# x and Wk by column halves, G half by half, and an earlier place for the copies of x2's transposes

### Which function is being tuned?

```python
def attention(x, Wq, Wk, Wv, Wo):              # x: (8, 2048, 2048), one batch item per core
    q = jnp.einsum('bse,ef->bsf', x, Wq)
    k = jnp.einsum('bse,ef->bsf', x, Wk)
    v = jnp.einsum('bse,ef->bsf', x, Wv)
    qT, kT, vT = (jnp.swapaxes(a, 1, 2) for a in (q, k, v))
    w = jax.nn.softmax(jnp.einsum('bes,bfs->bef', qT, kT) / np.sqrt(64), axis=-1)
    o = jnp.swapaxes(jnp.einsum('bef,bfs->bes', w, vT), 1, 2)
    return jnp.einsum('bse,ef->bsf', o, Wo)

def ffn(x, w1, b1, w2, b2):                    # w1, w2 made ternary
    h = jax.nn.gelu(jnp.einsum('bsd,fd->bsf', x, absmean_quant(w1)) + b1, approximate=False)
    return jnp.einsum('bsf,df->bsd', h, absmean_quant(w2)) + b2

x = layernorm(x + attention(x, Wq, Wk, Wv, Wo))
x = layernorm(x + ffn(x, w1, b1, w2, b2))
```

### What does the change do?

It has two parts. First, the ring brings the left column halves of all of x's tiles, then the right halves, and the same for Wk. G is made accordingly: with the left halves rows 0 to 3 of its blocks in columns 0 to 1023, with the right halves rows 8 to 11 in columns 1024 to 2047, each in all eight PSUM banks as the tiles come; the rest follows in six units of four banks. ScalarE's copies out and the semaphore counts go with it, and T's left half waits for the left halves of Wk alone. Second, in the LayerNorm loop ScalarE's `x2T_out(m - 2)` goes from behind the activation that writes x2 of block m to in front of the wait for block m's variance.

```diff
--- before.py
+++ after.py
@@ -31,28 +31,17 @@
 NJ = 8
 
 
-G_UNITS = [[0], [1], [2], [3], [4, 12], [5, 13], [6, 14], [7, 15], [8, 9], [10, 11]]
-
-
-def g_pieces(u):
-
-    out, bank = [], 0
-    for r in G_UNITS[u]:
-        for c in range(r // 4, 4):
-            lo = max(c * 512, r * P)
-            out.append((r, bank, lo, (c + 1) * 512 - lo))
-            bank += 1
-    return out
+
+
 
 
 def ring_keys():
 
     keys = []
     st = 0
-    for s in range(nE):
-        keys += [("x", s, 0), ("x", s, 1)]
-    for k in range(nE):
-        keys += [("wk", k, 0), ("wk", k, 1)]
+    for kind in ("x", "wk"):
+        for h in range(2):
+            keys += [(kind, s, h) for s in range(nE)]
     for m in range(nE):
         for _ in range(5):
             keys.append(("st", st, 0)); st += 1
@@ -291,12 +280,12 @@
         @blk.tensor
         def _(t):
 
-            def g_unit(s, u):
-                for r, b, lo, w in g_pieces(u):
-                    bb = (u % 2) * 4 + b
-                    mm = t.matmul(bank(bb, 1, 512 - w), xb[:, s * E + r * P:s * E + r * P + P],
-                                  xb[:, s * E + lo:s * E + lo + w], start=(s == 0), stop=(s == nE - 1))
-                return mm
+            def g_piece(s, r, b, c):
+
+                lo = max(c * 512, r * P)
+                w = (c + 1) * 512 - lo
+                return t.matmul(bank(b, 1, 512 - w), xb[:, s * E + r * P:s * E + r * P + P],
+                                xb[:, s * E + lo:s * E + lo + w], start=(s == 0), stop=(s == nE - 1))
 
             def g_transposes(m, dst):
                 for j in range(m + 1, nE):
@@ -304,21 +293,29 @@
                                      gmat[:, m * E + j * P:m * E + j * P + P], ident[:])
                 mm.then_inc(t_tr, 1)
 
-            for s in range(nE):
-                released(t, ("x", s, 0))
-                released(t, ("x", s, 1))
-                mm0 = g_unit(s, 0)
-                mm1 = g_unit(s, 1)
-                if s == nE - 1:
-                    mm0.then_inc(t_g, 1)
-                    mm1.then_inc(t_g, 1)
-            for u in range(2, 10):
-                t.wait_ge(a_g, u - 1)
+            for h in range(2):
                 for s in range(nE):
-                    mm = g_unit(s, u)
-                    if u == 9 and s == 9:
+                    released(t, ("x", s, h))
+                    for r in range(4):
+                        if h == 1 and s == 0:
+                            t.wait_ge(a_g, r + 1)
+                        for c in range(2):
+                            mm = g_piece(s, 8 * h + r, 2 * r + c, 2 * h + c)
+                mm.then_inc(t_g, 1)
+            for h in range(2):
+                t.wait_ge(a_g, 6 + 2 * h)
+                for s in range(nE):
+                    for r in range(4):
+                        mm = g_piece(s, 8 * h + 4 + r, 4 * h + r, 2 * h + 1)
+                mm.then_inc(t_g, 1)
+            for u in range(4):
+                t.wait_ge(a_g, 9 + u)
+                for s in range(nE):
+                    for i in range(4):
+                        mm = g_piece(s, 2 * u + i // 2, 4 * (u % 2) + i, 2 + i % 2)
+                    if u == 3 and s == 9:
                         t.wait_ge(a_id, 1)
-                        t.wait_ge(a_g, 9)
+                        t.wait_ge(a_g, 13)
                         g_transposes(0, t0bank)
                         g_transposes(1, t1bank)
                 mm.then_inc(t_g, 1)
@@ -327,14 +324,13 @@
             for m in range(nE):
                 for h in range(2):
                     n = 2 * m + h
-                    if n == 0:
+                    if n < 2:
                         for k in range(nE):
-                            released(t, ("wk", k, 0))
-                            released(t, ("wk", k, 1))
+                            released(t, ("wk", k, h))
                     if n < 2:
                         t.wait_ge(v_tr, n + 1)
                     if n == 2:
-                        t.wait_ge(a_g, 10)
+                        t.wait_ge(a_g, 14)
                     if n >= 3:
                         t.wait_ge(a_T, n - 2)
                     if h == 0:
@@ -539,11 +535,11 @@
 
             v.memset(ones[:], 1.0)
             v.memset(eps[:], 1e-5).then_inc(v_c, 1)
-            for s in range(nE):
-                for h in range(2):
+            for h in range(2):
+                for s in range(nE):
                     cast(("x", s, h), xb[:, s * E + h * HALF:s * E + h * HALF + HALF])
-            for k in range(nE):
-                for h in range(2):
+            for h in range(2):
+                for k in range(nE):
                     cast(("wk", k, h), wkb[:, k * E + h * HALF:k * E + h * HALF + HALF])
 
 
@@ -731,16 +727,25 @@
             s.copy(ident[:], idf[:]).then_inc(a_id, 1)
 
 
-            for u in range(10):
-                s.wait_ge(t_g, u + 1)
-                last = len(G_UNITS[u]) - 1
-                b = 4 * (u % 2)
-                for i, r in enumerate(G_UNITS[u]):
-                    nb, w = 4 - r // 4, E - r * P
-                    op = s.copy(gmat[:, r * E + r * P:(r + 1) * E], bank(b, nb, nb * 512 - w))
-                    b += nb
-                    if i == last:
-                        op.then_inc(a_g, 1)
+            def g_out(r, b, n, hi):
+
+                lo = max(r * P, hi - n * 512)
+                return s.copy(gmat[:, r * E + lo:r * E + hi], bank(b, n, n * 512 - (hi - lo)))
+
+            for h in range(2):
+                s.wait_ge(t_g, h + 1)
+                for r in range(4):
+                    g_out(8 * h + r, 2 * r, 2, HALF * (h + 1)).then_inc(a_g, 1)
+            for h in range(2):
+                s.wait_ge(t_g, 3 + h)
+                for r in range(4):
+                    op = g_out(8 * h + 4 + r, 4 * h + r, 1, HALF * (h + 1))
+                op.then_inc(a_g, 1)
+            for u in range(4):
+                s.wait_ge(t_g, 5 + u)
+                for i in range(2):
+                    op = g_out(2 * u + i, 4 * (u % 2) + 2 * i, 2, E)
+                op.then_inc(a_g, 1)
 
             def stat(j):
                 key = ("st", j, 0)
@@ -780,6 +785,8 @@
             s.wait_ge(v_c, 1)
             for m in range(nE):
                 p = m % 2
+                if m >= 2:
+                    x2T_out(m - 2)
                 s.wait_ge(v_var, m + 1)
                 if m >= 2:
                     s.wait_ge(v_rs, m - 1)
@@ -789,8 +796,6 @@
                     s.wait_ge(t_x, m - 1)
                 s.activation(x2b[:, p * 2048:p * 2048 + 2048], zbuf[:, p * 2048:p * 2048 + 2048], AF.Identity,
                              bias=mr[:, p:p + 1], scale=rstd[:, p:p + 1]).then_inc(a_xb, 1)
-                if m >= 2:
-                    x2T_out(m - 2)
                 s.wait_ge(v_x2, m + 1)
                 s.dma_start(out=bass.AP(x2_h, m * P * E, [[E, P], [1, E]]),
                             in_=x2f[:, p * 2048:p * 2048 + 2048]).then_inc(c_x2[p], 16)
```

### What does the profiler show before the change?

One profiled execution on the slowest core, in us unless ns is written; L12 is line 12 of the kernel. 1 busy time (PEld: TensorE's weight loads), 2 busy tenths in 40 slices (PEclk: granted clock), 3 DMA queues, 4 the chain that ended last, 5 costly groups with the idle time before them and its releaser, 6 DMA issues.

```text
span 3246.8 us, 35669 instructions; the slowest of 8 cores (3234.0 to 3246.8 us)
## 1 busy us (share of the span) xinstructions
PE 3039.8 (94%) x14045; PEld 1396.5 (43%) x14330; DVE 1241.2 (38%) x1230; ACT 584.2 (18%) x789; POOL 0.2 (0%) x4
## 2 busy tenths in 40 slices
PE   5999899999999866659999999999999999999998
PEld 2544344444444333324444444444444444444443
DVE  3200033311222543345555546555333334633336
ACT  0145422365022111112111111111100000000000
POOL 0000000000000000000000000000000000000000
PEclk9999999999999988889999999999999999999999
DMA  9556556798255633336777998877442424742322
GB/s 281 167 162 189 190 186 233 247 317 266 81 190 188 202 125 135 117 116 223 230 232 231 288 276 268 236 228 229 144 185 78 156 78 161 267 156 78 152 81 117
DMA packets 145750, 607.49 MB, mean 187 GB/s; under 512 B 16304, under 2 KB 16432, under 8 KB 135216
## 3 DMA queue, kind: packets, MB, share of 16 engines
q1 hardware_dynamic: 112896, 503.37, 48.7%
q10 hardware_dynamic: 32688, 101.82, 8.4%
HBM read 504.46 MB, written 100.66 MB: 186 GB/s over the span
## 4 chain that ended last, share of the span: by engine, by line
PE 91%; DVE 3%; issue 2%; DMA 2%; ACT 1%; DVEq 0%; ACTq 0%; SPq 0%
PE ps L478 27%; PE ps L501 26%; PE ps L449 7%; PE ps L371 7%; PE ps L414 7%; PE ps L393 7%; PE ps L345 6%; PE ps L297 3%; DMA fring<-x_tm 2%; PE ps L428 1%; ACT x2T L777 1%; DVE zbuf L639 1%; DVE oacc L717 0%; DVE bst L689 0%; DMA fring<-wq_t 0%
## 5 line engine op out<-in xcount | busy, mean ns | idle before, releaser
L478 PE MATMUL ps<-x2T,w1q 128*128 128x512 bf16 x4013 | 880.3, 380 | 4.5 <-issue 0.2
L501 PE MATMUL ps<-w2g,hg 128*128 128x512 bf16 x4014 | 879.9, 379 | 4.3
L478 PEld LDWEIGHTS ps<-x2T,w1q 128*128 128x128 bf16 x4096 | 400.1, 98 | 484.1 <-issue 0.8
L501 PEld LDWEIGHTS ps<-w2g,hg 128*128 128x128 bf16 x4096 | 400.0, 98 | 484.0
L717 DVE TENSOR_TENSOR oacc<-ps,oacc 128x2048 f32<-128x2048 f32 x128 | 293.2, 2291 | 542.7 <-PE ps L501 516.6
L531 DVE TENSOR_SCALAR msk<-fring,thr 128x1024 bf16<-128x1024 f32 x250 | 178.8, 750 | 393.6 <-DMA w2q_h<-w2q 193.2
L748 ACT ACTIVATE fring<-fring 128x1024 f32<-128x1024 f32 x256 | 269.4, 1054 | 296.0 <-DMA fring<-w2t 253.1
L819 ACT ACTIVATE hst<-ps,b1sb 128x1024 bf16<-128x1024 f32 x128 | 142.5, 1113 | 733.1 <-PE ps L478 727.3
L449 PE MATMUL ps<-m,lring 128*128 128x512 bf16 x1000 | 237.7, 399 | 2.3 <-issue 1.3
L345 PE MATMUL ps<-wkb,gmat 128*128 128x512 bf16 x1002 | 226.0, 384 | 9.9 <-DVE gmat L554 7.7
L371 PE MATMUL ps<-tmat,lring 128*128 128x512 bf16 x1004 | 220.1, 379 | 1.0
(11 more groups left out here) (58 smaller groups left out, 794.9 us busy)
## 6 DMA issues: line engine op xcount, KB each, us to landing
fring<-w_t SPq DMA_DIRECT2D x256, 512.0 KB, 5.9
fring<-w2t SPq DMA_DIRECT2D x256, 512.0 KB, 6.7
w2g<-w2q_h SPq DMA_DIRECT2D x16, 4096.0 KB, 14.7
fring<-x_tm SPq DMA_DIRECT2D x64, 512.0 KB, 6.5
h_h<-hst ACTq DMA_DIRECT2D x128, 256.0 KB, 4.2
w2q_h<-w2q ACTq DMA_DIRECT2D x64, 512.0 KB, 4.6
hg<-h_h SPq DMA_DIRECT2D x16, 2048.0 KB, 19.3
fring<-wk SPq DMA_DIRECT2D x32, 512.0 KB, 7.4
```

What stands on the lines that cost most here:

```text
L478: mm = t.matmul(bank(b + c), w1q[:, (f % NW1Q) * 2048 + k * P:(f % NW1Q) * 2048 + k * P + P], x2T[:, hs * 16384 + k * HALF + c * 512:hs * ...
L501: mm = t.matmul(bank(st + c), hg[:, k * HALF + j * P:k * HALF + j * P + P], wg[:, k * E + c * 512:k * E + c * 512 + 512], start=(k == 0), ...
```

### How fast was the old version?

| | before |
|---|---|
| median of 3 executions | 3249.92 us (3249.5 to 3251.11) |
| profiled execution | 3248.38 us, span 3246.8 us on its slowest core (core 4) |
| PE busy | 3039.8 us (94%) |
| VectorE busy | 1241.2 us (38%) |
| ScalarE busy | 584.2 us (18%) |
| DMA, mean over the span | 187 GB/s |

### What did the forecast say?

The prediction took TensorE to bound the kernel, with the change acting at two places where it waits. 3250 - 160 (LayerNorm stage) - 18 (G), and a few us of new waits, gave 3076 us, range 3060 to 3125.

### What happened to the run time?

Change in run time: -5.5%.

The changed kernel took 0.9447 of the time before (95% interval 0.9424 to 0.9469): 3067.15 and 3072.46 us against a median of 3249.71 us, a gain of 179.7 us.

The account below looks back on a forecast made before the run.

Parts of the forecast that it names:

- 160 in the LayerNorm stage: LayerNorm stage: with the copy in front, thirteen periods save 11.5 us each and the first wait about 10, 160 us.
- 18 in G: Start of the kernel: 21 blocks of G at 0.87 us, made while x arrives, save 18 us before T.
- new waits at the hand-over to the first FFN product: After the LayerNorm stage, at the hand-over to the FFN: new waits cost a few us.
- a block at 15.1 us: LayerNorm stage: 64 matmuls in 14.0 us and 16 transposes in about 0.9, some 15.1 us with issue.
- dividing 10.74 us by the 49 matmuls: LayerNorm stage: a rate of 10.74 us for 49 matmuls puts a block of 64 at 14.0 us.
- the issue time that it added: LayerNorm stage: issue included with a block's matmuls (14.0 us) and transposes (about 0.9), giving some 15.1 us.
- nothing new would hold the shorter blocks: LayerNorm stage: DVE's roughly 11 us of work a block and the four half tiles fit in 15 us.
- The strongest rival: LayerNorm blocks stay at 26 us through the five-slot ring, and G's finer pieces stall TensorE: 3260 us; slower had chance 0.01.
- Its other half: G: finer pieces stall TensorE at the bank hand-over, part of the way to 3260 us; slower had chance 0.01.
- The count: G during x's arrival: the new order makes 52 of 136 blocks, not 31, so 21 fewer are left.
- a half tile comes every 2.0 us: Start: x's half tiles arrive every 2.0 us, and G's 3328 columns per half tile fit, taking 1.42 us.
- Wk has arrived by then: Start, after G: Wk is already there, and the rest follows TensorE's pace.

### Why was the prediction right, and where a term was off?

The change gained 179.7 us (ratio 0.9447, 0.9424 to 0.9469); the forecast was 174, from 160 in the LayerNorm stage and 18 in G, less about 4 for new waits at the hand-over to the first FFN product.

**The main cause is the place of one copy in ScalarE's order.** TensorE's transposes of block m-1 need ScalarE's copy of block m-2's out of PSUM. Before, that copy stood behind a wait for block m's variance, which needs block m's last matmul, so TensorE stood still after each block until VectorE and ScalarE had gone through the statistics, the root and the write of x2. Yet the copy needs none of that: its input was made a block earlier. Moved in front and nothing else changed, the kernel gained 163.9 us, and TensorE's wait fell from 134.3 to 0.5 us. With the copy half-way, behind the root, 79.1 us of the wait remained and the stage gained 54 us of 164: the price follows the place.

**The price is the wait and the clock after it.** Of the stage's 164.3 us (399.6 to 235.3), 133.8 are the wait; 16.3 us came back in the matmuls (237.7 to 221.4 us for 1000 of them) and 11.3 in the transposes (28.2 to 16.9), together 161.4. The granted clock over 100 us of the stage was 0.84 before and 1.00 after. The prediction counted this in the right way, by taking the block's new length from a stretch without breaks instead of subtracting the idle time alone, which would have given 134. It put a block at 15.1 us; the chain shows 14.71. About half of the surplus came from dividing 10.74 us by the 49 matmuls that the chain lists, though the trace holds only 1000 of the stage's 1024: 64 took 13.8 us, not 14.0. The rest is the issue time that it added, of which the chain shows next to none.

**That nothing new would hold the shorter blocks** was right. The strongest rival said that the ring's loads would keep blocks at 26 us; DMA went from 116 to 218 GB/s in a stretch of the stage and no wait of TensorE in the stage grew. Its other half, finer pieces of G stalling TensorE where PSUM banks change hands, came to 2.1 us of waiting for ScalarE's copies on the slowest core, against 1.3 before. The few us of new waits expected at the hand-over to the FFN did not come: from the first matmul of the first FFN product to that of the second it took 885.4 us before and 884.9 after.

**G's term was the mis-sized one: 18 us forecast, 13.4 measured.** The new order makes more of G while x arrives, so that T, the product after G, can start earlier. The count was exact: 21 of G's 136 blocks (128x128) fewer are left after x's last tile, and the time from there to T went from 97.7 to 79.4 us, which is 18.3. The step that failed took x's arrival as given ("a half tile comes every 2.0 us") while the change altered the order of that very arrival. With column halves x's last cast came 5.0 us later (61.6 to 66.6 us, mean of the cores), and all of that went to T's start. It came late again, at 65.0 us, with the copy put back and only the new order of G left; that kernel gained 15.3 us. It is the order of addresses and not the new work: with Wk's tiles put back in row order, and TensorE doing the same, Wk's casts took 50.6 us and not 55.6; with x itself stored half by half, its last cast came at 59.5 us in the one execution profiled. The DMA engines were nearly as busy and moved less. The stretch from 66 to 110 us of core 0, before and then changed (last three columns: granted clock, DMA share, GB/s):

```profile
66.00:110.00 44.00, 42.71 (x222) 20.76 (x220) 18.40 (x27) 8.65 (x6) 0.00 (x0) 1.00 0.99 318
```

```profile
66.00:110.00 44.00, 38.98 (x227) 21.03 (x231) 15.65 (x23) 7.87 (x14) 0.00 (x0) 1.00 0.97 274
```

**Wk by halves gained nothing**, as the prediction implied ("Wk has arrived by then"): with Wk in the old order the ratio to before was 0.9456 (0.9440 to 0.9471) against 0.9447, and T started at 145.2 us against 145.9. The gain at the start is x's order and G's.

The two errors, 4 us too little in the stage and 5 us too much in G, nearly cancel, and that was luck. What remains between the forecast of 3076 us and the measured 3070 is mainly the few us set aside for a hand-over that cost none.

### What carries over to other kernels?

When an engine waits for a copy, ask what that copy itself waits for: one that stands in an in-order queue behind a wait for newer data is paid for in full by whoever needs its buffer, and here it could be moved in front of that wait for nothing, because its input had long been there. Price the gain by a whole period against the same work in a stretch without breaks, so that the clock's part is in it. And when a change reorders loads, don't carry their old rate over: the order of addresses is part of the rate.

### What did the runs show of the hardware?

Tiles of 128 rows of 4 KB arrived more slowly when the other 4 KB of each row was left for a later pass: 32 half tiles of Wk took 50.4 to 50.6 us in row order (four kernels) and 55.1 to 58.0 us by halves (three kernels). Why the memory does so, no run shows.

The clock's price did not follow the length of the break. In the LayerNorm stage TensorE stood still for 9.6 us a block in the kernel before (134.3 / 14), and for 5.7 us with the copy behind the root (79.1 / 14). In the block read of each, the granted clock of the 16 transposes behind the break was 0.50, and the matmul after them started 1.66 us after the first of them (1114.79 to 1116.45 us before; 1222.21 to 1223.87). In the changed kernel, without breaks and at a granted clock of 1.00, it was 0.89 us (1147.63 to 1148.52). That is 104 ns against 56 ns for a transpose, the clock's two levels, 1.2 and 2.4 GHz. The Trainium skill, on the page "TensorE: Matmul & The Clock Gate", section "Wait — 56ns, not 53.3ns?", gives 106.7 and 55.6 ns from start to start for 128 columns at 1.2 and 2.4 GHz. The traces agree at both levels, within 3%. The stage's matmuls took 399 ns in the mean with the longer breaks, 401 with the shorter and 379 without any.

A break need not cost clock at all. T has a break of about 10 us near its end in both kernels (339.74 to 350.03 us before, 326.18 to 336.45 after, on the slowest cores). The chain's lines for the 18 matmuls behind it show a fall on core 4 of the kernel before (granted clock 0.71 from 350.0 to 355.8 us) and none on core 0 of the changed one (1.00 from 336.5 to 340.4 us):

```profile
350.03 5.73 PE ps L345 x18
```

```profile
336.45 4.04 PE ps L341 x18
```

This is not the change's doing. The clock fell near T's end on some cores of either kernel, and on others not: the mean of T's matmuls was 379 to 384 ns on the eight cores before and 379 to 383 ns after. It is the larger part of why the slowest cores differ more than the means: T's first matmul to the next product's took 238.2 us on core 4 before (231.8 to 234.2 on the other seven) and 233.5 on core 0 after, with 226.0 and 221.9 us of it busy in T's matmuls. From the slowest core of one to that of the other the LayerNorm stage ends 181.3 us earlier (1463.12 to 1281.80), and on the mean of the cores 177.6.
